# Attention over the real rows, the last aggregation tile in four column groups, and the first transfer behind an identity

**Profile.** How to read it: one execution, slowest core, us unless ns; L and a number is a source line. 1 busy time by engine, 2 the same in 40 slices (tenths; PEclk the granted TensorE clock), 3 DMA queues, 4 the chain that set the end, 5 groups by cost and what they waited for, 6 DMA issues and landing times.

```text
span 1529.5 us, 31902 instructions
## 1 busy us (share of the span) xinstructions
PE 1408.1 (92%) x13478; PEld 943.0 (62%) x13478; DVE 1120.3 (73%) x1853; ACT 751.5 (49%) x666; POOL 13.5 (1%) x24
## 2 busy tenths in 40 slices
PE   3997767799999999999999999799999999999996
PEld 2544656544444444444444444348999999999996
DVE  3728766699633333598577777579999999999996
ACT  3744767722200000122101111297999999999970
POOL 0010000000000000000000000001000000000000
PEclk8999888889999999999999999999999999999998
DMA  2386999456430000122222233465031230330210
GB/s 89 88 261 222 308 301 272 115 131 152 117 110 27 27 27 28 42 48 48 55 69 83 82 89 102 138 198 154 2 96 36 62 96 20 78 96 9 51 39 19
DMA packets 207180, 152.66 MB, mean 100 GB/s; under 512 B 174684, under 2 KB 174882, under 8 KB 201932
## 3 DMA queue, kind: packets, MB, share of 16 engines
q1 hardware_dynamic: 206784, 148.99, 35.2%
q10 hardware_dynamic: 288, 2.10, 0.3%
HBM read 91.77 MB, written 34.05 MB: 82 GB/s over the span
## 4 chain that ended last, share of the span: by engine, by line
PE 82%; DVE 8%; DMA 6%; issue 2%; ACT 2%; POOL 0%; SPq 0%; DVEq 0%; ACTq 0%; POOLq 0%
PE PS L542 27%; PE PS L1376 27%; PE PS L474 19%; DMA arena<-arena 4%; PE PS L571 3%; DVE rows L1130 2%; PE PS L1324 1%; PE PS L1293 1%; DVE arena L1213 1%; PE PS L1339 1%; PE PS L1343 1%; PE PS L435 1%; DVE small L1208 1%; DVE small L1009 1%; ACT neigh_code L903 1%
## 5 line engine op out<-in xcount | busy, mean ns | idle before, releaser
L1376 PE MATMUL PS<-arena,rows 128*128 128x130 f16 x7744 | 461.3, 224 | 14.9 <-DVE rows L1130 14.9
L1376 PEld LDWEIGHTS PS<-arena,rows 128*128 128x128 fp8e5 x7744 | 460.0, 99 | 16.4 <-DVE rows L1130 16.2
L934 ACT ACTIVATE rows<-arena,small 128x2816 int8<-128x2816 f32 x176 | 448.1, 2628 | 13.3 <-DMA arena<-f_rows 7.0
L542 PE MATMUL PS<-rows,arena 128*128 128x512 f16 x1936 | 422.8, 380 | 5.4 <-DVE rows L362 3.4
L542 PEld LDWEIGHTS PS<-rows,arena 128*128 128x128 bf16 x1936 | 188.2, 98 | 231.5 <-DVE rows L362 3.9
L474 PE MATMUL PS<-arena 128*128 128x512 f16 x1320 | 293.5, 383 | 9.9 <-DMA arena<-arena 9.9
L474 PEld LDWEIGHTS PS<-arena 128*128 128x128 f16 x1320 | 129.5, 99 | 164.0 <-issue 16.1
L389 ACT ACTIVATE small<-small 128x1 f32<-128x1 f32 x88 | 17.6, 199 | 366.0 <-DVE small L311 366.0
L487 DVE TENSOR_SCALAR arena<-neigh_code 128x2816 bf16 (+1 forms) x44 | 71.2, 1618 | 129.6 <-PE PS L542 129.6
L1130 DVE SCALAR_TENSOR_TENSOR rows<-rows,small,neigh_code 128x704 int32<-128x704 int32 x176 | 158.7, 940 | 4.2 <-PE PS L1376 4.0
L1133 DVE SCALAR_TENSOR_TENSOR rows<-rows,neigh_code 128x704 int32<-128x704 int32 x176 | 144.5, 880 | 1.5 <-PE PS L1376 1.5
(11 more groups left out here) (163 smaller groups left out, 1075.0 us busy)
## 6 DMA issues: line engine op xcount, KB each, us to landing
rows<-in_adj SPq DMA_DIRECT2D x21, 1354.0 KB, 7.4
arena<-f_rows SPq DMA_DIRECT2D x8, 1408.0 KB, 9.8
self_rows<-arena SPq DMA_DIRECT2D x22, 256.0 KB, 3.1
arena<-self_rows SPq DMA_DIRECT2D x22, 256.0 KB, 2.6
x_rows<-rows SPq DMA_DIRECT2D x22, 256.0 KB, 2.0
h_rows<-arena SPq DMA_DIRECT2D x22, 256.0 KB, 2.0
arena<-h_rows SPq DMA_DIRECT2D x22, 256.0 KB, 2.8
arena<-x_rows SPq DMA_DIRECT2D x8, 704.0 KB, 8.0
```

Source lines behind the costliest of these rows:

```text
L542: ins = pe.matmul(PS[:, 6 + s, :], blk[:, s, j, :], Y[:, j, part, :], start=j == 0 and part == 0, stop=j == NT - 1 and part == 1)
L934: act.activation(signs[:, s % SRING, :], frow[h % 2][:, :], ACT.Sign, bias=nf2[:, h, j:j + 1], scale=-1.0).then_inc(S("l_sign"), 1)
L1376: ins = pe.matmul(PS[:, b, :].rearrange("p (s c) -> p s c", s=2)[:, :, c:c + OC], near8[:, unit(h, part, j) % RING, i * P:(i + 1) * P], pi ...
```

**Timings so far.**

| | before |
|---|---|
| median of three runs | 1522.14 us |
| the profiled execution's own time | 1531.3 us |
| its span | 1529.5 us |
| TensorE matmul busy | 1408.1 us, 92% of the span |
| VectorE busy | 1120.3 us, 73% |
| ScalarE busy | 751.5 us, 49% |
| Pool busy | 13.5 us, 1% |
| mean granted TensorE clock | 0.963 of full speed |
| share of TensorE in the chain that ended last | 82% |
| first load of weights, 1024 KB, issue to landing | 5.6 us |
| fp32 matmul of 512 columns, mean duration | 595 ns |

**Computes.**

```python
# in each layer: h = relu(layernorm(x)); x = x + layer(h, adj)
# layer 0
s = adj @ h[:, 0]
relu(h @ w_self.T + s[:, None] * sum(w_neigh, axis=1)[None, :])
# layer 1: first aggregation
agg = (adj > 0) @ h / max(deg, 1)
relu(concat([h @ W_self + b_self, agg @ W_nb + b_nb]) @ W_comb + b_comb)
# layer 2: second aggregation, at most 64 neighbours of each row kept
nb_mean = keep @ h / max(cnt, 1)
leaky_relu(h @ W_line.T + b_line) + where(cnt > 0, leaky_relu(nb_mean @ W_nb.T + b_nb), 0)
# layer 3: 8 heads of 64
Wh = einsum('nd,hdo->hno', h, W)
e = leaky_relu(f1[:, :, None] + f2[:, None, :], negative_slope=0.2)
att = softmax(where(adj > 0, e, -9e15), axis=-1)
elu(einsum('hnm,hmo->hno', att, Wh))
```

**Change tried.** Signs and masks of attention are computed over 2708 columns in place of 2816, and the masks' padding columns are set to zero once. In both aggregations the last row tile uses the first 32 columns of each adjacency block: the 44 matmuls go in turn to four column groups of TensorE, each with its own 32 partitions of the bank; VectorE copies the bank to SBUF, and one fp32 matmul with a matrix of four stacked 32 x 32 identities (`fold`, built by Pool) adds the four parts. SP's first transfer waits for the first of Pool's identities.

```diff
--- before.py
+++ after.py
@@ -26,6 +26,7 @@
 SRING = 24
 LAST = 4
 LONE = 32
+LANE = 32
 HEAD_BANKS = [2, 3, 6, 7]
 TAKES = [(0, 2), (2, 2), (4, 2), (6, 1), (7, 1)]
 A_BYTE = 0x78
@@ -119,7 +120,7 @@
         X = Xf.rearrange("p (t n) -> p t n", n=D)
         Yr = XY[:, NT * D:NT * D + NT * H * OC]
         Z = sb("arena", [P, 14080], f32)
-        SMALL = sb("small", [P, 416], f32)
+        SMALL = sb("small", [P, 440], f32)
 
         def carve(region, byte, shape, dt):
             size = {f32: 4, i32: 4, f16: 2, bf16: 2, u8: 1, i8: 1}[dt]
@@ -216,6 +217,7 @@
         Fw = carve(SMALL, 792, [2, KT, 2 * H], f16)
         before = carve(SMALL, 1048, [NT + P], bf16)
         tri = carve(SMALL, 1348, [P], bf16)
+        fold = carve(SMALL, 1604, [LANE], f32)
 
         PS = ctx.enter_context(nc.psum_tensor("PS", [P, 8, D], f32))
         PSf = PS[:, :, :].rearrange("p a b -> p (a b)")
@@ -226,6 +228,7 @@
         junk_v = carve(small2, 512, [N], bf16)
         junk_s = carve(small2, 5928, [N], u8)
         tmpx = carve(small2, 8640, [D], f32)
+        quarters = tmpx
         nf2 = carve(small2, 0, [H, NT], f32)
         code = carve(small2, 704, [H, NT], i32)
         expo = carve(small2, 1408, [H, NT], i32)
@@ -494,6 +497,9 @@
             def update(t, s):
                 if l == 1 and isinstance(t, int) and t == NT - 2:
                     project_dve(dve, l + 1, "first tiles")
+                if isinstance(t, int) and t == NT - 1:
+                    dve.wait_ge(S("g_part"), l)
+                    dve.tensor_copy(quarters[:, :], PS[:, 6 + s, :]).then_inc(S("g_quarters"), 1)
                 dve.wait_ge(S("g_mm"), b0 + t + 1)
                 if inner(t, 1):
                     dve.wait_ge(S("g_x"), b0 + t)
@@ -532,11 +538,24 @@
         def aggregate_pe(pe, l):
             b0 = NT * (l - 1)
             pe.wait_ge(S("p_free"), NT * (l + 1))
+            pe.wait_ge(S("fold"), 5)
 
             def aggregate(t, s):
                 pe.wait_ge(S("g_blk"), b0 + t + 1)
                 if inner(t, 2):
                     pe.wait_ge(S("g_t1"), b0 + t - 1)
+                if isinstance(t, int) and t == NT - 1:
+
+                    for j in range(NT):
+                        for part in range(2):
+                            g = 2 * (j % 2) + part
+                            ins = pe.matmul(PS[LANE * g:LANE * (g + 1), 6 + s, :], blk[:, s, j, 0:LANE], Y[:, j, part, :],
+                                            start=j < 2, stop=j >= NT - 2, tile_position=(0, LANE * g))
+                    ins.then_inc(S("g_part"), 1)
+                    pe.wait_ge(S("g_quarters"), l)
+                    pe.matmul(PS[0:LANE, 6 + s, :], fold[:, :], quarters[:, :], start=True, stop=True)\
+                      .then_inc(S("g_mm"), 1)
+                    return
                 for j in range(NT):
                     for part in range(2):
                         ins = pe.matmul(PS[:, 6 + s, :], blk[:, s, j, :], Y[:, j, part, :],
@@ -595,6 +614,7 @@
         @block.sync
         def _(sp):
 
+            sp.wait_ge(S("ident"), 1)
             sp.dma_start(raw[0], w_self0.rearrange(by_rows, p=P)).then_inc(S("raw0"), 16)
 
             def load_x(t, s4):
@@ -822,6 +842,11 @@
                                base=0, pattern=[[1, P]], channel_multiplier=-1).then_inc(S("cst"), 1)
             pool.affine_select(out=pick[:, :, :], in_=pick[:, :, :], compare_op=ALU.not_equal, fill=1.0,
                                base=0, pattern=[[-1, NT], [0, P]], channel_multiplier=1).then_inc(S("cst"), 1)
+            pool.memset(fold[:, :], 0.0).then_inc(S("fold"), 1)
+            for g in range(P // LANE):
+                pool.wait_ge(S("fold"), g + 1)
+                pool.affine_select(out=fold[:, :], in_=fold[:, :], compare_op=ALU.not_equal, fill=1.0,
+                                   base=-LANE * g, pattern=[[-1, LANE]], channel_multiplier=1).then_inc(S("fold"), 1)
             for n, slot in ((2, 1), (3, 0), (4, 2)):
                 pool.wait_ge(S("w_tr"), n * KT)
                 pool.memset(adj_in[slot][:, N:NP].bitcast(f32), 0.0).then_inc(S("cst"), 1)
@@ -931,7 +956,7 @@
                         act.wait_ge(S(f"frow{h % 2}"), 16 * (h // 2) + 16)
                     if s >= SRING:
                         act.wait_ge(S("l_mask"), unit((s - SRING) // NT, 1, (s - SRING) % NT) + 1)
-                    act.activation(signs[:, s % SRING, :], frow[h % 2][:, :], ACT.Sign,
+                    act.activation(signs[:, s % SRING, 0:N], frow[h % 2][:, 0:N], ACT.Sign,
                                    bias=nf2[:, h, j:j + 1], scale=-1.0).then_inc(S("l_sign"), 1)
                     if h == 0 and j == NT - 1:
 
@@ -1116,6 +1141,7 @@
                 dve.tensor_tensor(xp[:, part, 1, :], SD[:, part, :], xp[:, part, 0, :], ALU.subtract)\
                    .then_inc(S("w_x"), 1)
 
+            used = N // 4
             Vi = V[:, :, :].rearrange("p a b -> p (a b)").bitcast(i32).rearrange("p (a b) -> p a b", a=NT)
             Mi = masks[:, :, :].rearrange("p a b -> p (a b)").bitcast(i32).rearrange("p (a b) -> p a b", a=RING)
             Si = signs[:, :, :].rearrange("p a b -> p (a b)").bitcast(i32).rearrange("p (a b) -> p a b", a=SRING)
@@ -1127,10 +1153,10 @@
                 if u >= RING:
                     dve.wait_ge(S("l_free"), u - RING + 1)
                 if part == 0:
-                    dve.scalar_tensor_tensor(Mi[:, u % RING, :], Si[:, s, :], code[:, h, j:j + 1], Vi[:, j, :],
+                    dve.scalar_tensor_tensor(Mi[:, u % RING, 0:used], Si[:, s, 0:used], code[:, h, j:j + 1], Vi[:, j, 0:used],
                                              ALU.bitwise_and, ALU.bitwise_and).then_inc(S("l_mask"), 1)
                 else:
-                    dve.scalar_tensor_tensor(Mi[:, u % RING, :], Si[:, s, :], -1, Vi[:, j, :],
+                    dve.scalar_tensor_tensor(Mi[:, u % RING, 0:used], Si[:, s, 0:used], -1, Vi[:, j, 0:used],
                                              ALU.bitwise_xor, ALU.bitwise_and).then_inc(S("l_mask"), 1)
 
             def bank_of(b, k):
@@ -1212,6 +1238,7 @@
                 dve.wait_ge(S(hi), n)
                 dve.tensor_tensor(to[:, :, 1, :], SD[:, :, :], to[:, :, 0, :], ALU.subtract).then_inc(S(sem), 1)
 
+            dve.memset(masks[:, :, N:NP].bitcast(i32), 0).then_inc(S("pads"), 1)
             for t in range(3, NT):
                 heads_out(t)
                 if t == GT + 1:
```

**Predicted.** TensorE was taken to set the pace in both aggregations, with attention waiting for masks. First aggregation -5, second -2.6, attention -1.5 and start +1 sum to -8.1 us, so 1514 us, range 1507 to 1521.

**Outcome.** New time over old: 0.9905, so faster.

The kernel takes 1514.43 us after the change (median of 11 runs, 1509.79 to 1515.67) against 1528.36 us before (median of 11 runs, 1519.8 to 1532.17): a ratio of 0.9905, 95% interval 0.9888 to 0.9922. The first three runs of before had a median of 1522.14, 6 us lower than that of the eleven. The profiled execution took 1515.5 us with a span of 1513.8, against 1529.5 before, so the two traces differ by 15.7 us.

A forecast was written before the change was run, and what follows sets the result against it.

The forecast's parts named there:

- the first aggregation: Last row tile in four column groups; VectorE copies at once, TensorE goes straight on: 9.7 less 4.5 gives 5 us.
- the start: First transfer goes out after Pool's first select; between TensorE 5.7 us later and up to 2 us earlier, +1 taken.
- attention: Masks of 677 words in place of 704: 28 ns less each, about seven on the chain at eight heads, 1.5 us.
- the second aggregation: Last tile in column groups; copy and fold end near 968.2, so the update starts 2.6 us earlier.
- ScalarE's shorter signs are off the path: In attention, narrowing the signs on ScalarE was given no gain in the sum.
- pure latency: Second aggregation: the chain behind the last update moves as a whole, so the update's 2.6 us are gained in full.
- Pool's delay before the select is its own: Case at the start: the weights land near 19 us and TensorE's start at 13.4 slips by 5.7 us.
- the transfers cause it: Better case at the start: without transfers Pool is ready near 5 us and TensorE starts up to 2 us earlier.

**Why the prediction was right, and what it had wrong.**

The forecast was 1514 us, in a range of 1507 to 1521; 1514.43 was measured. The time is right partly by luck: it was reckoned as 8.1 us off a before of 1522.14, while the eleven runs of before have a median of 1528.36 and the gain is 13.9 us (0.95%). So a starting point that was 6.2 us too low made up for a gain that was 5.8 us too small. The direction was right, and so were the sizes for the first aggregation and the start; attention was put much too small, and the second aggregation much too large.

**The main cause of the measured gain is attention**, where the forecast put 1.5 us and the traces show 9.9. With the narrower signs and masks alone the kernel took 1520.33 us against 1526.65, a ratio of 0.9933 (0.9911 to 0.9956), and its trace shows the same 9.9 us. Two effects make it up. VectorE works without a pause from the collection of the head before's results up to TensorE's gap, 18 masks among that, so all of them shorten the gap, by 0.50 us a head (2.13 to 1.63 us), 3.5 us over seven gaps; the forecast counted seven masks a head, at 28 ns each, and eight heads. The larger effect, 6.4 us, was not in the sum at all: in the trace of before the matmuls took 1.59 us more behind four of the seven gaps. Behind the first of them the granted clock was 0.63 and then 0.52 of full speed over 2 us each, that is the lower level for most of them. With the shorter gap this happened behind none. One more VectorE instruction of 0.64 us in each of seven heads, put into the new kernel, brought the gaps to about 2.19 us, dips behind three of seven, and 1522.9 us. Each kernel was traced once, so how many dips a typical execution of before has is not shown.

**"ScalarE's shorter signs are off the path" was wrong.** In the profile before, the chain gives ScalarE 2%, but it was busy nearly throughout: 59.74 of the 60.60 us of a head with a dip. With the masks narrowed alone, ScalarE was busy all of the 59.60 us of a head, and the kernel took 1525.45 us, 0.9989 of before (0.9974 to 1.0004); with the signs alone it took 1527.51 us, 1.0008 of before (0.999 to 1.0027). The six heads from the first gap to the last took 360.36 us before, 60.06 each, so the masks alone could win half a microsecond a head before ScalarE bound, and they won that (357.24 us). Narrower signs alone left VectorE's chain, and so the gaps of 2.13 us, as they were. Both had to be shortened.

**The first aggregation** was forecast at 5 us and shows 5.07: 44 grouped matmuls in 2.56 us (3 was forecast), then 0.69 for the copy and 1.04 for the fold (0.6 was forecast from the mean of one fp32 matmul record, and the fold is two records). The two misses cancel. VectorE was idle and copied at once, and TensorE went straight on into a stage that it bounds.

**The second aggregation** was forecast at 2.6 us and gave 0.15. The update did start earlier after its tile (8.24 us in place of 9.70 in the kernel with this tile whole), 1.46 us rather than 2.6: the fold took 1.92 us and not 0.6. Of that, 1.04 us is its time at full clock, and the rest came from TensorE having idled 3.73 us for the copy and running at half clock. The step that failed is that the chain behind the update was taken for pure latency, which moves as a whole. TensorE has work of its own there: behind the last row tile it projects the heads of three tiles, twelve matmuls each, and the attention terms of the last three row tiles stand between and behind them in its order. Before, these matmuls hid behind a transfer (TensorE still waited 0.31 us for it); now the first of them takes 4.40 us in place of 2.75 at the lower clock, and the chain runs through TensorE from there to the last terms. With this tile whole again, and all else of the change in place, the kernel took 1512.38 us, no more than with the groups.

**The start**, where the first transfer now waits for Pool's first select (the instruction that completes an identity), was forecast at +1 us and came at +1.42. That lay between two cases: Pool's delay before the select is its own (+5.7), or the transfers cause it (up to -2). Both were partly true: the transfers do stretch Pool's wait before its first select (11.0 to 11.3 us with them, 7.3 to 7.5 without, in eight traces), but 7.3 us remain; TensorE would start no later only with 5.9 or less (7.31 less 1.42), and the better case had assumed under 4. With the wait left out again the first matmul started at 13.12 us in place of 14.79, and the kernel took 1513.05 us, too little less than 1514.43 to tell. The GPSIMD page of the Trainium skill ("GPSIMD Engine Reference", Instruction dispatch) gives about 6 us for the first call of a freshly loaded kernel of Pool's, for loading its code, with nothing to see in the profile. The 7.3 us are near that, but no run here shows that they are code loading.

The traces differ by 1.65 us more between the two aggregations' ends, and that is not the change's doing but a dip that one of them happens to have. Behind the 3.4 us gap at the start of the second aggregation, 176 matmuls took 39.85 us before and 38.16 after. They took 39.85 again in two other kernels that share this stage with after (the one with the longer gap in attention and the one without the wait at the start).

**What to carry to other kernels.**

Before calling an engine off the path, compare the work it has in one period of the loop with the mean period: ScalarE, with 59.60 us of work in a mean of 60.06, left 0.46 us to gain, and narrowing its neighbour's work alone gained about that. A short gap in front of TensorE can cost more than its length (here 2.13 us, and in four cases of seven 1.59 us of slower matmuls behind it), so value a shortening at the gap and at what the granted clock does behind it. Moving work of the last tile pays where the next stage starts at once on the same engine, and not where another engine is still busy and TensorE has its own queue of work to get through.

**What the runs showed of the hardware that was not expected.**

- In attention, whether the clock dips went with the length of the gap. In eight traces with seven such gaps each, none of 32 gaps of 1.62 to 1.84 us had a dip behind it, and 13 of 24 gaps of 2.13 to 2.74 us had. Each dip cost the matmuls about 1.6 us. Gaps between 1.84 and 2.13 us did not occur. What decides among the longer gaps is not shown; the kernel before and the one with narrower signs alone had their four dips behind the same four gaps.
- Four column groups of 32 with 512 moving columns each ran 44 matmuls in 2.56 us against 9.66 for full ones, at the full clock, though their moving operands differ.
- Pool's first select of the program started 7.3 to 7.5 us after its memsets with no transfer under way, and 11.0 to 11.3 us after them where 2 MB of loads had been issued in the first 4 us. What it waits for is not in the trace and stays open.
